# Row maxima turned into rows as fp32 words by TensorE's transpose mode

**Trace summary.** How to read it: one execution, slowest core, us unless ns; L and a number is a source line. 1 busy time by engine, 2 the same in 40 slices (tenths; PEclk the granted TensorE clock), 3 DMA queues, 4 the chain that set the end, 5 groups by cost and what they waited for, 6 DMA issues and landing times.

```text
span 2245.2 us, 34296 instructions
## 1 busy us (share of the span) xinstructions
PE 2104.9 (94%) x14282; PEld 770.4 (34%) x14282; DVE 1419.0 (63%) x1923; ACT 1242.2 (55%) x1588; POOL 645.4 (29%) x365
## 2 busy tenths in 40 slices
PE   4799999999999989889999999999999998889997
PEld 3233333333444322223333333333344442222232
DVE  1977788775867667787564444444434446788762
ACT  1344444444566576777665444444445555677785
POOL 0466677666322000000004444444520000000010
PEclk9899999999999998999999999999999998999998
DMA  7000000000100020000000000000000000000000
GB/s 195 1 1 1 1 1 1 1 1 1 39 1 2 1 54 1 1 1 20 1 1 15 1 1 1 1 1 1 1 1 1 1 1 1 1 1 1 1 6 14
DMA packets 17003, 21.14 MB, mean 9 GB/s; under 512 B 8465, under 2 KB 14033, under 8 KB 16081
## 3 DMA queue, kind: packets, MB, share of 16 engines
q1 hardware_dynamic: 16848, 18.95, 3.1%
HBM read 17.90 MB, written 1.05 MB: 8 GB/s over the span
## 4 chain that ended last, share of the span: by engine, by line
PE 57%; DVE 6%; ACT 6%; issue 2%; POOL 0%; DVEq 0%; ACTq 0%
PE banks L1314 7%; PE banks L1291 7%; PE banks L1273 7%; PE banks L1322 5%; PE banks L1218 4%; DVE neg_max L1586 4%; PE banks L1362 4%; ACT probs L1477 3%; PE banks L1229 3%; PE banks L1344 3%; PE banks L1369 2%; PE banks L1331 2%; PE banks L1206 2%; PE banks L1201 2%; PE banks L1297 2%
## 5 line engine op out<-in xcount | busy, mean ns | idle before, releaser
L1586 DVE TENSOR_REDUCE neg_max<-banks 128x2 f32<-128x1024 f32 (+1 forms) x640 | 712.4, 1133 | 306.1 <-PE banks L1273 304.3
L1477 ACT ACTIVATE probs<-banks 128x1024 f32<-128x1024 f32 (+1 forms) x640 | 641.9, 1023 | 384.9 <-PE banks L1297 302.2
L1676 POOL TENSOR_TENSOR probs<-probs 128x1024 f32<-128x1024 f32 x192 | 462.1, 2433 | 327.8 <-PE banks L1314 275.7
L1273 PE MATMUL banks<-qk 64*128 64x512 bf16 (+1 forms) x2048 | 302.0, 387 | 30.9 <-DVE neg_max L1586 20.0
L1291 PE MATMUL banks<-qk 64*128 64x512 bf16 (+1 forms) x2048 | 304.3, 383 | 24.5 <-DVE neg_max L1586 11.0
L1314 PE MATMUL banks<-probs,vs 128*32 128x512 f32 x2048 | 246.0, 597 | 0.5 <-ACT probs L1477 0.3
L1680 POOL TENSOR_TENSOR heads_out<-heads_out,recip 128x512 f32<-128x512 f32 x32 | 40.6, 1267 | 714.2 <-ACT recip L1495 714.2
L1666 POOL TENSOR_TENSOR rope_buf<-rope_buf 128x512 f32<-128x512 f32 (+1 forms) x104 | 129.7, 1265 | 265.3 <-DVE rope_buf L1538 265.3
L1291 PEld LDWEIGHTS banks<-qk 64*128 64x128 bf16 (+1 forms) x2048 | 85.9, 94 | 295.8 <-issue 116.6
L1273 PEld LDWEIGHTS banks<-qk 64*128 64x128 bf16 (+1 forms) x2048 | 91.3, 94 | 252.9 <-issue 67.0
L1322 PE MATMUL banks<-probs,vs 128*32 128x512 f32 x1024 | 146.0, 645 | 0.0
(11 more groups left out here) (157 smaller groups left out, 2499.2 us busy)
## 6 DMA issues: line engine op xcount, KB each, us to landing
wide_self<-self_in SPq DMA_DIRECT2D x2, 1536.0 KB, 7.8
wide_cross<-cross_in SPq DMA_DIRECT2D x2, 1536.0 KB, 9.6
region<-kept_in SPq DMA_DIRECT2D x3, 768.0 KB, 4.4
probs<-mod_w_in SPq DMA_DIRECT2D x1, 1600.0 KB, 6.3
xs<-x_in SPq DMA_DIRECT2D x4, 256.0 KB, 7.4
wide_self<-self_in SPq DMA_DIRECT2D x16, 64.0 KB, 7.7
wide_cross<-cross_in SPq DMA_DIRECT2D x16, 64.0 KB, 8.4
wide_self<-kept_in SPq DMA_DIRECT2D x1, 1024.0 KB, 4.9
```

What stands on the lines that cost most here:

```text
L1273: last = nc.tensor.matmul(to, q_side(G, st.p, ql)[rows, q * P:(q + 1) * P], k_side(G, st.p, kl)[rows, 0:nk], start=n == 0, stop=n == len(t ...
L1477: last = nc.scalar.activation(probs[0:a.nk, st.slot, :, :], banks[0:a.nk, st.fill.bank:st.fill.bank + 2, :], ACT.Exp, scale=a.scale)
L1586: last = nc.vector.tensor_reduce(to, src, AXIS_X, ALU.max, negate=True)
L1676: last = nc.gpsimd.tensor_tensor(so_far, so_far, probs[:, G.probs[st.p, st.t].slot, :, :], ALU.add)
```

**Starting point.**

| | value |
|---|---|
| median of 3 runs | 2241.62 us (2236.36 to 2244.09) |
| the profiled execution: its own time, its span | 2247.0 us, 2245.2 us |
| TensorE matmul (PE) busy | 2104.9 us, 94%, 14282 instructions |
| VectorE (DVE) busy | 1419.0 us, 63%, 1923 instructions |
| ScalarE (ACT) busy | 1242.2 us, 55%, 1588 instructions |
| GpSimd (POOL) busy | 645.4 us, 29%, 365 instructions |
| chain that ended last | PE 57%, DVE 6%, ACT 6%, issue 2% of the span |

**Task.**

```python
for layer in (0, 1, 2, 3):
    h = modulate(ln(x)); q, k, v = heads(h @ Wq), heads(h @ Wk), heads(h @ Wv)     # layer 1 self: normed h itself
    x = x + softmax(q @ k.T * scale) @ v @ Wo                                      # softmax subtracts the row maximum
    h = modulate(ln(x)); x = x + softmax(heads(h @ Wq2) @ heads(ctx @ Wk2).T * scale) @ heads(ctx @ Wv2) @ Wo2
    h = modulate(ln(x)); x = x + feed_forward(h)
```

**Patch.**

`parts` becomes fp32, and TensorE turns it into rows in transpose mode with the fp32 identity `ident32`. The cast writes the bf16 high half into a small tile of its own, `high`; the parts step now makes two reduces, one that copies the high half out of `neg_max` as fp32 and one that adds up the low half. The wait for the rows of two groups before moves from the cast to the parts, and the planner's duration of the parts goes from 110 to 200 ns. To make room, `rope_table` moves into columns 4096 to 5119 of `wide_cross`.

```diff
@@ -443,9 +443,9 @@
         fill.fill = red.fill = fill
         G.maxima.append(red)
     key = tm + 0.9 * span
-    cast = pl.add("cast", "dve", key - 5, 90, [G.maxima[-1], *G.maxima, old2 and old2.rows], G=G)
+    cast = pl.add("cast", "dve", key - 5, 90, [G.maxima[-1], *G.maxima], G=G)
     minus = pl.add("minus", "dve", key - 5, 90, [cast], G=G)
-    G.parts = pl.add("parts", "dve", key - 5, 110, [minus], G=G)
+    G.parts = pl.add("parts", "dve", key - 5, 200, [minus, old2 and old2.rows], G=G)
     minus.cast, G.parts.minus = cast, minus
     G.rows = pl.add("rows", "pe", key - 5, 300, [G.parts], banks=1, G=G)
     if a.wide:
@@ -852,13 +852,15 @@
         wide_self, wide_cross = sb("wide_self", [P, WIDE_N]), sb("wide_cross", [P, WIDE_N])
         ctx_all = sb("ctx_all", [P, 4, B * NC])
         xs, hs = sb("xs", [P, B, N]), sb("hs", [P, B, N])
-        rope_buf, rope_table = sb("rope_buf", [P, 2, 2, N]), sb("rope_table", [P, 2, N])
+        rope_buf = sb("rope_buf", [P, 2, 2, N])
+        rope_table = wide_cross[:, 4096:5120].rearrange("p (k n) -> p k n", k=2)
         hqk = wide_self[:, 4096:6144].rearrange("p (r k n) -> p r k n", r=2, k=2)
         ln = sb("ln", [P, 3, N])
         vs, vc = sb("vs", [P, VALUE_SLOTS, 1024]), sb("vc", [P, 2, 1024])
         qk, ck = sb("qk", [P, QK_UNITS, 4, N], BF16), sb("ck", [P, 2, 2, 2, 4 * NC], BF16)
         his = sb("his", [P, 2, N], BF16)
-        parts, shift = sb("parts", [P, 2, QT, P], BF16), sb("shift", [P, 2, N], BF16)
+        parts, shift = sb("parts", [P, 2, QT, P]), sb("shift", [P, 2, N], BF16)
+        high = sb("high", [P, 2, QT, 4], BF16)
         neg_max = sb("neg_max", [P, 2, QT, 4, 2])
         probs = sb("probs", [P, PROB_SLOTS, 2, N])
         heads_out, recip = sb("heads_out", [P, OUT_SLOTS, 2, N]), sb("recip", [P, N])
@@ -983,7 +985,7 @@
                         lo = 32 * i + 16 * par
                         sp.dma_start(dsel2[lo:lo + 16, lo:lo + 16],
                                      dsel[32 * i:32 * i + 16, 32 * i:32 * i + 16]).then_inc(const_loaded, 16)
-                sp.dma_start(rope_table[:].rearrange("p k c -> p (k c)"),
+                sp.dma_start(wide_cross[:, 4096:5120],
                              kept_in[:, KEPT_AT["rope_c"][0]:KEPT_AT["rope_c"][0] + 2 * N]).then_inc(const_loaded, 16)
                 sp.dma_start(wide_self[:, 0:3072], self0_in[:, 0:3072]).then_inc(sems["w0self"], 16)
                 load_out_weights(sp, wide_self, self0_in, sems["w0self"])
@@ -1277,8 +1279,7 @@
                         if fresh("pe", G.parts):
                             pe.wait_ge(*done(G.parts))
                         for q in range(QT):
-                            last = nc.tensor.matmul(bank(st)[:, q * P:(q + 1) * P], parts[:, G.par, q, :], ident[:],
-                                                    start=True, stop=True)
+                            last = nc.tensor.transpose(bank(st)[:, q * P:(q + 1) * P], parts[:, G.par, q, :], ident32[:])
                     elif kind == "scores":
                         if fresh("pe", G.shift):
                             pe.wait_ge(*done(G.shift))
@@ -1524,7 +1525,7 @@
                         if st.cross_k is None:
                             last = nc.vector.tensor_tensor(rope_buf[:, st.r, :, :],
                                                            filled.unsqueeze(1).broadcast_to([P, 2, N]),
-                                                           rope_table[:], ALU.mult)
+                                                           rope_table, ALU.mult)
                         else:
                             src = filled[:, 0:4 * NC].rearrange("p (g k) -> p g k", k=NC)
                             to = rope_buf[:, st.r, :, 0:4 * NC].rearrange("p b (g k) -> p b g k", k=NC)
@@ -1588,25 +1589,23 @@
                         for x in G.maxima:
                             if fresh("dve", x):
                                 dve.wait_ge(*done(x))
-                        if G.n >= 2 and fresh("dve", pl.groups[G.n - 2].rows):
-                            dve.wait_ge(*done(pl.groups[G.n - 2].rows))
-                        split = parts[:, G.par, :, :].rearrange("p q (h c) -> p q h c", c=32)
                         with nc.allow_low_precision(reason="the high half of a maximum, its low half follows"):
-                            last = nc.vector.tensor_reduce(split[:, :, :, 0], neg_max[:, G.par, :, :, 0:1], AXIS_X,
+                            last = nc.vector.tensor_reduce(high[:, G.par, :, :], neg_max[:, G.par, :, :, 0:1], AXIS_X,
                                                            ALU.max)
                     elif kind == "minus":
                         if fresh("dve", st.cast):
                             dve.wait_ge(*done(st.cast))
-                        split = parts[:, G.par, :, :].rearrange("p q (h c) -> p q h c", c=32)
-                        last = nc.vector.tensor_reduce(neg_max[:, G.par, :, :, 1], split[:, :, :, 0:1], AXIS_X, ALU.max,
-                                                       negate=True)
+                        last = nc.vector.tensor_reduce(neg_max[:, G.par, :, :, 1], high[:, G.par, :, :].unsqueeze(3),
+                                                       AXIS_X, ALU.max, negate=True)
                     elif kind == "parts":
                         if fresh("dve", st.minus):
                             dve.wait_ge(*done(st.minus))
+                        if G.n >= 2 and fresh("dve", pl.groups[G.n - 2].rows):
+                            dve.wait_ge(*done(pl.groups[G.n - 2].rows))
                         split = parts[:, G.par, :, :].rearrange("p q (h c) -> p q h c", c=32)
-                        with nc.allow_low_precision(reason="the low half of a maximum: one difference"):
-                            last = nc.vector.tensor_reduce(split[:, :, :, 1], neg_max[:, G.par, :, :, :], AXIS_X,
-                                                           ALU.add)
+                        nc.vector.tensor_reduce(split[:, :, :, 0], neg_max[:, G.par, :, :, 1:2], AXIS_X, ALU.max,
+                                                negate=True)
+                        last = nc.vector.tensor_reduce(split[:, :, :, 1], neg_max[:, G.par, :, :, :], AXIS_X, ALU.add)
                     elif kind == "shift8":
                         if fresh("dve", G.rows):
                             dve.wait_ge(*done(G.rows))
```

**Estimate beforehand.** Dense TensorE was taken to bound the wide stretches, TensorE and VectorE in turn the narrow one. The sum was 2241.6 + 10 (fp32 words) + 5 (extra reduce) = about 2257 us, range 2232 to 2286.

**After the run.** Run time went up by 1.6%.

The changed kernel takes 2276.62 us (median of 3 runs, 2272.66 to 2280.98) against 2241.62 before: a ratio of 1.0161 with a 95% interval of 1.012 to 1.0202. The change costs 35 us.

What follows compares the result with a forecast made beforehand.

Steps and rivals of the forecast that it cites:

- The fp32 words: Four 128x128 products per group become fp32: up to 26 us over 128 groups, half taken, 10 us reaching the end.
- The new order: All steps planned anew, as the parts step is entered longer and the cast waits less: about 15 us either way.
- the extra reduce: A fourth VectorE reduce per group, 29 us over 128 groups, mostly hidden in wide stretches; 5 us counted.
- What bounds the kernel: TensorE nearly gapless in wide self-attention stretches; in a narrow stretch TensorE and VectorE hand work back and forth.
- The way to the other side: Transposes cost no more than bf16 products, extra reduce hides, new order closes narrow TensorE gaps: 2228 us; faster 0.22.

**Why the prediction was right in direction and short in size.**

The time rose, as forecast, and 2276.6 us lies inside the range of 2232 to 2286; but the rise was forecast as 15 us and was 35. The main cause is twofold, and both halves were measured apart. The fp32 words make TensorE's step from maxima to rows longer: with them, in the old order of steps, the kernel took 2264.6 us, against 2242.8 for the same kernel with a bf16 product, so 21.8 us. The new order of steps, which the planner makes from an entry of 200 instead of 110 ns for the parts step, costs the rest: with it and the bf16 product the kernel took 2256.0 us, 13.2 above the same arithmetic in the old order. That the time lies inside the range is owed to its width and not to the sum, in which all three terms were off: 10 us for the fp32 words, which cost 21, 5 for the extra reduce, which cost nothing, and nothing for the new order, which cost 13.

- **What bounds the kernel.** That TensorE is the dense engine and that its added time reaches the end in large part held: of 33 us more TensorE time 21 reached the end, about two thirds, where three quarters were assumed. The cost of the fp32 words was spread over all four layers (3.8, 4.5, 5.3 and 6.5 us against the kernel before).
- **The fp32 words, forecast at 10 us.** This term was mis-sized; it measured 21. The step that failed: a row of the kernel before, "x8" fp32 matmuls of 128x128 in 1.16 us, was read as eight products, so four were put at up to about 0.6 us, and transpose mode was then granted half of the difference to 0.40. The row is four products: that line of the kernel makes four per sample. With a plain fp32 product in place of transpose mode, 512 products appeared as 1024 matmuls, eight in 1.16 us for four products, and the changed kernel took 2319.3 us instead of 2276.6. Transpose mode takes one matmul per 128x128 block, 0.66 us for four: 0.26 us per group more than bf16, not 0.1. That transpose mode is cheaper than an fp32 product was right, and by 43 us. The Trainium skill ("TensorE: Matmul & The Clock Gate", Terms) calls transpose mode 4x faster for FP32; here it is 1.16 / 0.66 = 1.8 times, and the measurement decides.
- **VectorE's extra reduce, forecast at 29 us of VectorE time and 5 us at the end.** It cost nothing: with the bf16 product and the old order put back, so that the extra reduce with its separate tile was left, the kernel took 2242.8 us, 0.9993 of before. The step that failed is the price of a whole reduce, 225 ns, for the fourth. The two reduces of the parts step do not need each other and overlap: the second starts 0.09 us after the first. In the kernel with only this part left they still took 222 and 215 ns each, and yet its four reduces took 0.71 us from start to end (739.83 to 740.54 us in its trace), against 0.70 for the three of before and 0.67 in the changed kernel, where writing fp32 also made the two shorter (180 and 178 ns in the mean). VectorE's total busy time fell by 2 us.
- **The new order, forecast at 15 us either way and so at zero in the sum.** It cost 13 us. Its size was within the bound, but it had a cause that could be looked for: with the entry at 130 ns the kernel took 2244.8 us and at 140 ns 2265.2, the bf16 product in both. From one to the other the stretch of layer 3 is 20 us longer at the same number of matmuls, and its mean granted clock falls from 0.96 to 0.91. In the changed kernel it is 0.92, against 0.95 in the old order with the same fp32 transposes. It isn't that a longer entry is worse by its length, since 200 ns took 2256.0. That the lower clock is the whole of the cost was read and not tried, as no run held the clock fixed, and which pattern of TensorE work drew it stays open.
- **The way to the other side**, that transposes cost no more than bf16 products and the new order closes gaps in the narrow stages, failed in both: the transposes cost more, and the order lost 13 us in the narrow layer 3.

**What to carry to other kernels.**

Count the products in the source before pricing a trace row: an fp32 product shows as two matmuls, so "x8" can be four products, and 128x128 words of fp32 cost more than bf16 to turn even in transpose mode (0.66 against 0.40 us for four). If a few exact halves in bf16 carry the value, leave them in bf16. An extra small reduce that does not wait for the one before it can cost far less than its own duration: here one of 0.21 us ended 0.08 us after its neighbour. Where a planner orders the steps from entered durations, a change of an entry is a change of its own: run the new arithmetic in the old order first, and then the order by itself, since here 10 ns in one entry moved the kernel by 20 us.

**What the runs showed of the hardware.**

- Small VectorE reduces of 16 results per partition differ by what they write: 2-byte results at a stride of 64 bytes took 215 to 224 ns in the mean, 4-byte results at a stride of 128 bytes 177 to 180, and 2-byte results side by side 167. Two of them that do not wait for each other overlap: in all 128 groups the second started 0.07 to 0.09 us after the first.
- The weight load that goes with a 128x128 block takes 98 ns (median) in bf16, 141 in fp32 transpose mode and 192 in an fp32 product, though the two fp32 forms have matmuls of the same 273 to 275 ns.
- The scatter between runs of one kernel goes with the granted clock: ten runs of the changed kernel with the bf16 product and the old order of steps spread from 2235 us at a mean clock of 0.981 to 2248 at 0.977.
- The mean clock differs by kernel. The 29 runs of the kernel before beside the experiments lay at 0.973 to 0.982. With the bf16 product, the new order lay at 0.970 to 0.976 (seven runs) and the order from an entry of 140 ns at 0.969 to 0.973 (four); the fp32 transposes in the old order lay at 0.978 to 0.980 (four). So these two orders came with a lower clock and the fp32 words did not. But the plain fp32 product in the new order lay at 0.980 to 0.983 (four), so the order alone does not set the clock.
